# Attention: the splits of the row maxima and the scaling of the output on GpSimd, the negation and one more PSUM copy on ScalarE

### What does this kernel compute?

```python
def _L1_attn_ref(x, w_q, w_k, w_v, w_o):
    HEADS = 32
    D_K = HIDDEN // HEADS            # 16
    q, k, v = (proj(w_q), proj(w_k), proj(w_v))
    scores = jnp.einsum('bhqd,bhkd->bhqk', q, k) / jnp.sqrt(jnp.float32(D_K))
    attn = jax.nn.softmax(scores, axis=-1)
    out = jnp.einsum('bhqk,bhkd->bhqd', attn, v)
    out = out.transpose(0, 2, 1, 3).reshape(B, S, HIDDEN)
    return jnp.einsum('bse,oe->bso', out, w_o)
```

### What was edited?

VectorE keeps the maxima and the inversion of the sums. GpSimd splits the maxima into high and low parts, no longer negated, and multiplies the output by the inverted sums. ScalarE negates with the scale of its row copy, and copies the turned output from PSUM to SBUF between the two exponentials of kt = 3; this copy, not the division, now frees the PSUM bank. GpSimd's splits of the next stage's weights are cut into pieces, one behind the division of each of the sets 7 to 10 and 20 to 25.

```diff
@@ gpsimd
-            g.pair_weights.split_wo(pool)
-            g.pair_weights.first_split(pool)
+            def split_maxima(w):
+                pool.wait_ge(max_done, 4 * STEPS * (w + 1) - EARLIER)
+                if w - 2 >= EARLY_SETS:
+                    pool.wait_ge(max_turned, turned_by(w - 2))
+                pool.tensor_scalar(parts[w % 2][:, :, 0, :], top[w % 2][:], 1.0, 0.0, ALU.mult, ALU.add).then_inc(top_hi, 1)
+                pool.wait_ge(top_hi, turned_by(w))
+                pool.tensor_tensor(parts[w % 2][:, :, 1, :], top[w % 2][:], parts[w % 2][:, :, 0, :].bitcast(F32),
+                                   ALU.subtract).then_inc(top_lo, 1)
+            def divide(s):
+                pool.wait_ge(inverted, s + 1)
...
+                pool.tensor_tensor(output_of(s), moved[s % 2][:, :, :, 0:DK],
+                                   rec[s % 2][:].unsqueeze(3).to_broadcast([P, STEPS, SET, DK]), ALU.mult).then_inc(o_done, 1)
+            for s in range(SETS):
+                if EARLY_SETS <= s + 1 < SETS:
+                    split_maxima(s + 1)
+                if s:
+                    divide(s - 1)
+                if s in WO_SPLITS:
+                    pairs.split_wo_piece(pool, WO_SPLITS.index(s))
+                if s in PAIR_SPLITS:
+                    pairs.first_split_piece(pool, PAIR_SPLITS.index(s))
+            divide(SETS - 1)
@@ tensor
-                    pe.wait_ge(o_done, out_at[place - FIRSTS] + 1)
+                    pe.wait_ge(o_moved, out_at[place - FIRSTS] + 1)
...
-                pe.wait_ge(minus_lo, turned_by(w))
+                pe.wait_ge(top_lo, turned_by(w))
@@ scalar
-                                     ACT.Copy).then_inc(rows_ready, 1)
+                                     ACT.Copy, scale=-1.0).then_inc(rows_ready, 1)
+            def move_out(s):
+                act.wait_ge(o_turned, s + 1)
+                if s >= 2:
+                    act.wait_ge(o_done, s - 1)
+                nc.scalar.activation(moved[s % 2][:], sums_of(s)[:, :, :, 0:DK + 1], ACT.Copy).then_inc(o_moved, 1)
...
                 exps(step, 0)
+                if kt == 3 and s:
+                    move_out(s - 1)
                 exps(step, 1)
@@ vector
-            def minus_high(w): ...
-            def minus_low(w): ...
-            def divide(s): ...
+            def invert(s):
+                dve.wait_ge(o_moved, s + 1)
+                if s >= 2:
+                    dve.wait_ge(o_done, s - 1)
+                nc.vector.reciprocal(rec[s % 2][:].unsqueeze(3), moved[s % 2][:, :, :, DK:DK + 1]).then_inc(inverted, 1)
...
                     if step + LEAD < TOTAL:
                         maximum(step + LEAD, item)
-                    if kt == 0 and item == 0 and EARLY_SETS <= s + 1 < SETS:
-                        minus_high(s + 1)
-                    if kt == 0 and item == 1 and EARLY_SETS <= s + 1 < SETS:
-                        minus_low(s + 1)
-                if kt == 2 and s:
-                    divide(s - 1)
-            divide(SETS - 1)
+                if kt == 3 and s:
+                    invert(s - 1)
+            invert(SETS - 1)
@@ PairWeights
+    def split_wo_piece(self, pool, c):     # 128x512: high part, then low part
+    def first_split_piece(self, pool, k):  # 128x512: scale, high part, low part
+        if k == 0:
+            pool.wait_ge(self.sc_in, 16)
+            pool.wait_ge(self.w_in, 16 * self.PIECES)
+        self.scale_piece(pool, 0, k)
+        self.high_piece(pool, 0, k)
+        self.low_piece(pool, 0, k)
```

More of the change, by code:

```diff
@@ L1944, in attend @@
         EARLIER = 4 * LEAD
-        OUTPUT_PIECES, PAIR_PIECES = range(2, 2 + KC), range(8, 8 + g.pair_weights.PIECES)
+        OUTPUT_PIECES, PAIR_PIECES = range(2, 2 + KC), range(12, 12 + g.pair_weights.PIECES)
+        WO_SPLITS, PAIR_SPLITS = range(7, 7 + KC), range(20, 20 + g.pair_weights.PIECES)
         qs = f.qs + [sb(f"qs{k}", [P, PAIRS, NB], F32R) for k in range(f.LOADED, RING)]
@@ L1950, in attend @@
         prob = [sb(f"prob{k}", [P, SET, NB]) for k in range(2)]
-        top, minus, rows = f.top, f.minus, f.rows
+        top, parts, rows = f.top, f.minus, f.rows
         o_sb = [f.hi[:, k, :].bitcast(F32) for k in range(2)]
-        rec = sb("rec", [P, STEPS, SET])
+        rec = [sb(f"rec{k}", [P, STEPS, SET]) for k in range(2)]
+        moved = [sb(f"moved{k}", [P, STEPS, SET, DK + 1]) for k in range(2)]
         p_first = [ps(f"first{k}", [P, NB]) for k in range(FIRSTS)]
@@ L1961, in attend @@
         selected, first_ready, second_ready = sem("selected"), sem("first_ready"), sem("second_ready")
-        minus_hi, minus_lo, max_turned, rows_ready, divided = (sem("minus_hi"), sem("minus_lo"), sem("max_turned"),
-                                                               sem("rows_ready"), sem("divided"))
+        top_hi, top_lo, max_turned, rows_ready = sem("top_hi"), sem("top_lo"), sem("max_turned"), sem("rows_ready")
+        inverted, o_moved = sem("inverted"), sem("o_moved")
         exp_done, pv_done, max_done = sem("exp_done"), sem("pv_done"), sem("max_done")
@@ L2008, in turned_by, with sums_of, output_of @@
             return w + 1 - EARLY_SETS
+        def sums_of(s):
+            return p_first[out_place(s) % FIRSTS][:].rearrange("p (t h d) -> p t h d", t=STEPS, h=SET)
+        def output_of(s):
+            per = HEADS // SET
+            tile, at = s // per * PER_BLOCK, s % per * SET * DK
+            return g.Y[:, tile:tile + PER_BLOCK, at:at + SET * DK].rearrange("p t (h d) -> p t h d", d=DK)
         def load_v(sp, w):
@@ L2077, in _ @@
         def _(pool):
-            g.pair_weights.split_wo(pool)
-            g.pair_weights.first_split(pool)
+            pairs = g.pair_weights
+            def split_maxima(w):
[8 more added lines that the diff above has]
+                pool.wait_ge(inverted, s + 1)
+                if s == 0:
+                    for k in range(2):
+                        pool.wait_ge(f.v_stored[k], 16 * TILES // 2)
+                pool.tensor_tensor(output_of(s), moved[s % 2][:, :, :, 0:DK],
[10 more added lines that the diff above has]
+            divide(SETS - 1)
         @block.tensor
@@ L2110, in turn_max @@
             def turn_max(w):
-                pe.wait_ge(minus_lo, turned_by(w))
+                pe.wait_ge(top_lo, turned_by(w))
                 second_free(maxima_place(w))
                 pe.transpose(p_second[maxima_place(w) % 2][0:QTILES * 2 * SET, 0, 0:P],
-                             minus[w % 2][:].rearrange("p t k h -> p (t k h)").bitcast(F32), g.ident[:]).then_inc(max_turned, 1)
+                             parts[w % 2][:].rearrange("p t k h -> p (t k h)").bitcast(F32), g.ident[:]).then_inc(max_turned, 1)
             def second(step, pair):
@@ L2217, in _ @@
             copy_out(SETS - 1)
+            move_out(SETS - 1)
         @block.vector
@@ L2224, in maximum @@
                 if step % STEPS == 0 and item == 0 and w - 2 >= EARLY_SETS:
-                    dve.wait_ge(minus_lo, turned_by(w - 2))
+                    dve.wait_ge(top_lo, turned_by(w - 2))
                 dve.wait_ge(first_ready, m + 1 - EARLIER)
@@ L2301, in load_wo @@
         sp.dma_start(self.wo_raw[:, c * DIM:(c + 1) * DIM], self.a["woT"][c * P:(c + 1) * P, :]).then_inc(self.wo_in, 16)
[L2303 to L2312, removed]
+    def split_wo_piece(self, pool, c):
+        at = slice(c * DIM, (c + 1) * DIM)
+        if c == 0:
+            pool.wait_ge(self.wo_in, 16 * KC)
+        pool.tensor_scalar(self.wo_hi[:, at], self.wo_raw[:, at], 1.0, 0.0, ALU.mult, ALU.add).then_inc(self.wo_hi_ready, 1)
+        pool.wait_ge(self.wo_hi_ready, c + 1)
+        pool.tensor_tensor(self.wo_lo[:, at], self.wo_raw[:, at], self.wo_hi[:, at].bitcast(F32),
+                           ALU.subtract).then_inc(self.wo_lo_ready, 1)
     def first_loads(self, sp, k):
@@ L2320, in first_loads @@
         sp.dma_start(self.raw[:, at], self.a["w132"][0][:, at]).then_inc(self.w_in, 16)
[L2322 to L2325, removed]
+    def first_split_piece(self, pool, k):
[5 more added lines that the diff above has]
+        self.low_piece(pool, 0, k)
     def load(self, sp, p):
@@ L2328, in load, with scale_piece, high_piece @@
         sp.dma_start(self.raw[:], self.a["w132"][p]).then_inc(self.w_in, 16)
+    def scale_piece(self, pool, p, k):
+        per = self.PIECE // P
+        blocks = self.raw[:, k * self.PIECE:(k + 1) * self.PIECE].rearrange("p (n k) -> p n k", k=P)
+        sc = self.scales[:, p, k * per:(k + 1) * per].unsqueeze(2).to_broadcast([P, per, P])
+        pool.tensor_tensor(blocks, blocks, sc, ALU.mult).then_inc(self.scaled, 1)
+    def high_piece(self, pool, p, k):
+        at = slice(k * self.PIECE, (k + 1) * self.PIECE)
+        pool.wait_ge(self.scaled, self.PIECES * p + k + 1)
+        pool.tensor_scalar(self.wh[p % 2][:, at], self.raw[:, at], 1.0, 0.0, ALU.mult, ALU.add).then_inc(self.hi_ready, 1)
@@ L2330, in scale, with low_piece @@
+    def low_piece(self, pool, p, k):
```

(15 more changed lines are left out.)

### Where does the old version spend its time?

How to read it: one execution, slowest core, us unless ns; L and a number is a source line. 1 busy time by engine, 2 the same in 40 slices (tenths; PEclk the granted TensorE clock), 3 DMA queues, 4 the chain that set the end, 5 groups by cost and what they waited for, 6 DMA issues and landing times. The chain is left out here.

```text
span 1850.4 us, 24181 instructions
## 1 busy us (share of the span) xinstructions
PE 1711.7 (93%) x7666; PEld 1055.7 (57%) x7666; DVE 1458.4 (79%) x2715; ACT 817.3 (44%) x1415; POOL 681.4 (37%) x419
## 2 busy tenths in 40 slices
PE   8988979777899995999899999999999999999997
PEld 2333324223677774876434333335778888888885
DVE  7999999999866666754699999884976776776677
ACT  7657474444413554321577777775521111111113
POOL 5998999996264554400001030001031131231000
PEclk8999999999998997999999999999999999999999
DMA  5434344331059998764533433310000000000002
GB/s 163 124 120 121 120 129 119 105 82 53 8 198 341 414 414 289 262 231 162 160 120 110 121 99 99 99 54 36 1 35 1 35 35 1 35 35 1 1 1 91
DMA packets 117471, 213.80 MB, mean 116 GB/s; under 512 B 20163, under 2 KB 42051, under 8 KB 116569
## 3 DMA queue, kind: packets, MB, share of 16 engines
q1 hardware_dynamic: 112225, 195.47, 31.6%
q0 software_dynamic: 5120, 16.78, 2.8%
HBM read 148.94 MB, written 63.24 MB: 115 GB/s over the span
## 5 line engine op out<-in xcount | busy, mean ns | idle before, releaser
L2228 DVE TENSOR_REDUCE early_top<-att_first 128x1 f32<-128x512 f32 x480 | 303.3, 683 | 35.8 <-PE att_first L2107 35.7
L562 DVE TENSOR_TENSOR_SCAN ssm_h<-ssm_da,ssm_dbx 128x512 f32<-128x512 f32 x256 | 303.8, 1206 | 1.8 <-ACT ssm_da L441 1.5
L283 POOL TENSOR_TENSOR ssm_dbx<-ssm_u,ssm_bbc 128x2048 f32<-128x2048 f32 x63 | 285.5, 4532 | 26.0 <-DVE ssm_h L562 25.4
L2189 ACT ACTIVATE att_prob<-att_second 128x1024 f32<-128x1024 f32 x256 | 248.0, 1023 | 88.7 <-PE att_second L2128 87.1
L653 PE MATMUL ssm_y<-ssm_hc,all_ident 128*128 128x512 f32 x384 | 214.4, 641 | 42.2 <-DVE ssm_hc L528 42.2
L441 ACT ACTIVATE ssm_da<-ssm_dt,ssm_minus_a 128x512 f32<-128x512 f32 x256 | 176.7, 691 | 167.6 <-DVE ssm_h L562 167.3
L2628 ACT ACTIVATE ffn_hh<-ffn_bank 128x256 fp32r<-128x256 f32 x112 | 43.1, 385 | 407.6 <-PE ffn_bank L2585 407.6
L127 PE MATMUL ffn_bank<-pairs_wh,last_XH 128*128 128x512 f32 x448 | 175.7, 392 | 0.2 <-DVE ffn_h L2652 0.2
L128 PE MATMUL ffn_bank<-pairs_wl,last_XH 128*128 128x512 f32 x448 | 175.7, 392 | 0.0
L129 PE MATMUL ffn_bank<-pairs_wh,last_XL 128*128 128x512 f32 x448 | 174.8, 390 | 0.0
L2336 POOL TENSOR_TENSOR pairs_raw<-pairs_raw,pairs_scales 128x512 f32<-128x512 f32 x42 | 42.2, 1040 | 314.1 <-DMA pairs_raw<-in_w 314.1
(11 more groups left out here) (359 smaller groups left out, 3737.9 us busy)
## 6 DMA issues: line engine op xcount, KB each, us to landing
all_X<-in_w SPq DMA_DIRECT2D x29, 769.0 KB, 11.3
ssm_bbc<-brow_dram SPq DMA_DIRECT2D x64, 256.0 KB, 4.1
ssm_cbs<-crow_dram SPq DMA_DIRECT2D x64, 256.0 KB, 3.4
sorted_x<-ssm_zero SPq DMA_DIRECT2D x47, 256.0 KB, 3.6
sorted_y<-exp_y SPq DMA_DIRECT2D x47, 256.0 KB, 11.5
mlps_raw<-in_w SPq DMA_DIRECT2D x14, 769.0 KB, 9.3
pairs_raw<-in_w SPq DMA_DIRECT2D x6, 1536.0 KB, 6.3
v_dram<-all_sums SPq DMA_DIRECT2D x16, 512.0 KB
```

The lines of the kernel that those rows point to most:

```text
L283: nc.gpsimd.tensor_tensor(dbx[:, n % 2], u[:, n // STATE % 2], bbc[:, n % RING, :].unsqueeze(1).to_broadcast([P, KC, NB]), ALU.mult).then_ ...
L562: nc.vector.tensor_tensor_scan(h[:, n % 2, c, :], da[:, i % 2, :], dbx[:, n % 2, c, :], 0.0, ALU.mult, ALU.add).then_inc(h_ready, 1)
L2189: nc.scalar.activation(prob[step % 2][:, js, :], p_second[second_place(step, pair) % 2][:], ACT.Exp, scale=DK ** -0.5).then_inc(exp_done, 1)
L2228: nc.vector.tensor_reduce(top[w % 2][:, qt, item:item + 1], p_first[first_place(m) % FIRSTS][:], AX.X, ALU.max).then_inc(max_done, 1)
```

### How long did it take before?

| | us |
|---|---|
| median of three runs | 1855.53 (1850.66 to 1855.57) |
| the profiled execution's span | 1850.4 |
| PE busy / DVE busy / ACT busy / POOL busy | 1711.7 / 1458.4 / 817.3 / 681.4 |
| first and last start of the exponentials (attention) | 892.8 and 1263.3 |
| in the stretch 1060 to 1120: PE / DVE / ACT / POOL busy | 57.55 / 55.00 / 44.23 / 16.95 |

### What happened to the run time?

Change in run time: +1.0%.

The changed kernel takes 1872.26 us, median of four runs (1868.61 to 1875.83), against 1854.05 us before: ratio 1.0101, 95% interval 1.0083 to 1.0119, so 18 us slower. Ratios are of runs in the fast state, which leaves out one of ten runs of the first experiment's kernel (7501 us). The profiled execution spans 1866.9 us, 16.5 us more than before, and nearly all of it lies in attention: the exponentials run from 892.9 to 1279.4 us, before from 892.8 to 1263.3.

The account below looks back on a forecast made before the run. Attention was taken as bound by a ring through TensorE and VectorE, with GpSimd's order entering the path; 10.6 + 1.5 - 1 = 11 us slower, forecast 1866 us, between 1855 and 1874.

Parts of the forecast that it names:

- A ring of first products, maximum, freed bank and weigh: In attention, a loop through TensorE and VectorE, neither engine's work alone, sets the pace: 2.70 us a step.
- Six pair pieces: In six attention sets, a pair-weight piece ahead of GpSimd's small splits makes TensorE stand still 1.5 us each: 9 us.
- four output pieces: In four attention sets, an output-weight piece ahead of GpSimd's small splits makes TensorE stand still 0.4 us each: 1.6 us.
- The rest: ScalarE's copy fits its idle time in steady state; last two sets and tail, through three engines, cost about 1.5 us.
- VectorE's relief: In attention, roughly 1.2 us per set leave VectorE off the path: at most 2 us back in all, 1 in the total.
- The sum, 11 us: Whole kernel: 10.6 us of TensorE standing still, plus 1.5 for last sets and tail, less 1: 11 us slower.

Follow-up runs that it names:

- the first experiment: The changed kernel with only GpSimd's order altered: weight piece right behind the split of the maxima, multiply last in the set; 1856.28 us, ratio 1.0017 to the kernel before.

### Why the prediction came out as it did

The main cause of the slowdown is the order of work on GpSimd. GpSimd did its operations in the order of its loop, and the change put a weight piece (1.04 + 0.62 + 1.27 us) and the output's multiply (0.62 us) between the moment at which a set's maxima are complete and their split into high and low parts. TensorE's turn of the maxima (their transpose, once per set) then waits, with 1.25 to 1.34 us of TensorE idle in front of it at five of the six pair pieces, and the turn itself comes 1.40 us late. With the piece moved behind the split, into 10 us in which GpSimd idles anyway, and nothing else altered, the kernel took 1856.28 us instead of 1872.26, against 1854 for the kernel before.

The forecast was 1866 us, between 1855 and 1874, from a sum of 11 us. The place and the mechanism of the stalls were right; the sum was too small, and a term was missing from it.

- *A ring of first products, maximum, freed bank and weigh sets the pace of 2.70 us a step, and VectorE's work beside it is off the path.* The second half is right. The period of a set is 11.74 us before and after, though VectorE's busy time in attention fell from 322 to 305 us. With 120 added VectorE operations in the kernel before, an ordinary set still took 11.74 us. That it is the ring, and not TensorE's own stream of matmuls (busy 57.55 of 60 us), which sets the pace is argued and not shown.
- *Six pair pieces hold TensorE up by 1.5 us each, four output pieces by 0.4 us each: 10.6 us.* Right in place and nearly in size, but too many. Five of the six pair pieces stalled TensorE, 5 x 1.40 = 7.0 us; the turn behind the fourth piece came late by the low clock and did not wait. Three of the four output pieces cost 0.30 us each, 0.9 us. In the fourth set TensorE had waited 0.61 us for a DMA instead, and that set was 0.4 us longer. Stalls behind weight pieces are thus 7.9 us.
- *The rest costs 1.5 us and VectorE's relief gives back 1.* The end of attention cost 1.0 us in the changed kernel; with the pieces out of the way the remainder was about 3 us by the ratio, and most of what the end does not account for went with longer waits for DMA. VectorE's relief was put at 1.2 us a set; its busy time fell by 0.5 us a set (322 less 305, over 32), and it gave nothing that shows: a set stayed at 11.74 us.
- *The sum, 11 us.* It came from durations at full clock, and had no term for what a pause does to TensorE's clock. The granted clock, 1.00 before over the whole of these sets, was 0.72 after the first stall and 0.50 for 12 us after the third. Of 14.4 us lost over the pair pieces, 7.0 were stalls and 7.4 the slow periods. That the time still fell between 1855 and 1874 us is partly luck: the working gave no term that reaches 18 us, and too large a sum for the stalls made up for a part of the missing one. The profiled run, 16.5 us over by its span, is the fastest of the four; their mean clock goes from 0.969 at 1868.61 us to 0.960 at 1875.83 us, so the slower ones seem to hold more of the same, which no trace of them shows.

That the clock follows from the stalls is borne out by the reordered kernel, which has neither: no turn waits for GpSimd, and the granted clock is 1.00 from 1130 to 1230. The Trainium skill, in "TensorE: Matmul & The Clock Gate", section "Part 1: The HAM clock gate (the "warmup" mystery)", says that the throttled state is the default and activity releases it; the trace fits this in part, with 1.00 in sets without a stall and 0.50 behind stalls of 1.3 us, though in the 12 us at 0.50 TensorE's matmuls are recorded busy without a break. That closeness of stalls is to blame is not borne out: with the pair pieces in every other set the kernel took 1871.45 us and its clock fell just the same. Why one stall is followed by a slow stretch and another is not was not settled.

### What carries over to other kernels?

Before work moves to an in-order helper engine, write down for each of its small outputs when the input is complete and when the reader wants it, and put long filler behind the urgent item, not ahead of it; here GpSimd had 10 us of idle time per set and the filler stood in the one busy microsecond. An engine that is 90% busy, as VectorE was here (55.00 of 60 us), need not be the one that sets the pace: ask whether it still waits for its input in every step. Its idle time still served: with it a set kept its length beside GpSimd's weight work, and without most of it two sets lost 6.5 us. And where a stall hits TensorE, price it above its own length; here 7.0 us of stalls over the pair pieces came with 7.4 us of lower clock.

### What did the hardware show beyond that?

- VectorE's small operations on SBUF stretch while GpSimd works, and its maxima from PSUM do not. In the kernel before with 120 added copies of 128x64 from SBUF to SBUF, 21 of them between 1000 and 1062, where GpSimd idles, took 0.18 us each; of the five beside GpSimd's 128x512 operations from 1063 to 1080 four took 0.68 to 1.08 us and one 0.23. The high part of the maxima there took 1.28 instead of 0.17 us, and the low part 0.70, while the maxima stayed at 0.68 us each. In the unaltered kernel before, the low part took 0.53 instead of 0.17 us at 1072.69 for the same reason, it seems, and its set was not longer.
- The Trainium skill, in "SBUF — State Buffer", section "SBUF: two separate sides", says that one pair of SBUF ports is shared by GpSimd and those VectorE operations that run in a 2-port mode or have two inputs in SBUF (against a GpSimd operation that reads SBUF), as an exclusive lock held for a whole instruction, and that the other side blocks. The low part has two inputs in SBUF; the 1.08 and 1.28 us of the one-input operations beside GpSimd operations of 1.27 us fit the lock only if they ran in such a mode, which no view here shows. So the lock itself is argued and not shown.
- A pause for DMA alone, 1.55 us up to 1195.70 with GpSimd idle, was also followed by a lower clock (0.76 in 1194 to 1200, 0.67 in 1200 to 1206). So such a slow stretch needs no wait for GpSimd ahead of it. Nor does every pause bring one: in the reordered kernel TensorE waited 1.28 us for a DMA ahead of 1188.39, and the granted clock stayed 1.00 from 1180 to 1230.
